# Attention in steps of one head pair of two batches instead of two head pairs of one batch

## The diff under test

A step now takes one head pair of two batches. Batches go through attention in pairs (`NSB` = 8 pairs of 512 tokens), a pair has `NS` = 8 steps, and a step has two units: the head pair in the first and in the second batch. The number of steps (64) and of units is the same. Projections and outputs have 512 moving columns; q of both batches goes to one bank (`QPS`), k to another (`KPS`), and ScalarE copies q, VectorE k. V is computed in units of 128 tokens by 512 features, two steps ahead (`v_unit`), and lies in X and in the space of the first weights (`wqk`). The high and the low part of Z have two buffers for one step each instead of a whole batch, the low part is subtracted on VectorE straight from PSUM, and the full copy is gone. The jobs of a batch are done for both at once, one for a step, over eight steps; the routing belongs to the pair just before instead of two before, and its last part (`route_final`, the scatter) stands in step 0 of the round after.

```diff
-NS = NPAIR // 2
+NS = NPAIR
+UNITS = 2 * NS
...
-        QKPS = SC[0]
+        QPS, KPS = SC[0]
...
 # GpSimd, batch
                 for s in range(NS):
-                    zb, zs = steps_back(b, s, 2)
-                    if s == 0 and valid(b - 2):
-                        route_rstd(pool, 1, b - 2)
-                    if s == 0 and valid(b + 1):
+                    if s == 1 and valid(b + 1):
                         prep_rstd(b + 1)
+                    if s == 4 and valid(b - 1):
+                        route_rstd(pool, 1, b - 1)
                     if valid(b):
                         normalise(b, 2 * s)
-                        normalise(b, 2 * s + 1)
-                    if s == 3 and valid(b - 2):
+                    if s == 0 and valid(b - 2):
                         pool.wait_ge(R[1]["x_done"], b - 1)
                         pool.wait_ge(R[1]["dest_ready"], b - 1)
-                    if valid(zb):
-                        z_low(zb, zs)
-                    if s == 3 and valid(b - 2):
+                    if valid(b):
+                        normalise(b, 2 * s + 1)
+                    if s == 0 and valid(b - 2):
                         route_scatter(pool, 1, 0)
...
 # ScalarE, batch
+                    if valid(tb):
+                        probT_even(tb, 2 * ts)
                     if valid(nb):
-                        qk_copy(nb, 2 * ns)
-                    if s == 3 and valid(b - 2):
-                        route_exp(1, b - 2)
+                        q_copy(nb, ns)
                     if valid(zb):
                         z_high(zb, zs)
...
+                    if valid(vb):
+                        v_copy(vb, vu)
+                    if s == 2 and valid(b + 1):
                         prep_hi(b + 1, 1 - par)
-                    if valid(zb):
-                        z_full(zb, zs)
+                    if s == 5 and valid(b - 1):
+                        route_tT(1, b - 1, [MB], TOK)
...
+                    if s == 6 and valid(b - 1):
+                        route_exp(1, b - 1)
...
 # VectorE
+            def z_low(b, s):
+                k = step_of(b, s)
+                dve.wait_ge(z_hi, k + 1)
+                nc.vector.tensor_tensor(zl[s % 2][:], Z[:], zh[s % 2][:].bitcast(F32), ALU.subtract).then_inc(z_lo, 1)
...
-                    if s == 0 and valid(b + 1):
+                    if s == 1 and valid(b + 1):
                         prep_stats(b + 1, 1 - par)
...
+                    if s == 4 and valid(b - 1):
+                        dve.wait_ge(o_added, b)
+                        route_stats(dve, 1, b - 1, x2)
+                        dve.wait_ge(R[1]["first"], b)
                     if valid(b):
                         maxima(b, 2 * s + 1)
                     if s == 0 and valid(b - 2):
-                        route_var(dve, 1, b - 2)
-                    if s == 0 and valid(b + 1):
+                        route_final(dve, 1, b - 2)
+                    if s == 1 and valid(b + 1):
                         prep_var(b + 1)
...
                     if valid(tb):
                         probT_odd(tb, 2 * ts)
-                    if s == 1 and valid(b + 1):
+                    if valid(zb):
+                        z_low(zb, zs)
+                    if s == 2 and valid(b + 1):
                         prep_lo(b + 1, 1 - par)
...
 # TensorE
+            def pe_project(b, s, par, o, hi, lo):
+                if s == 0:
                     pe.wait_ge(yT_lo, b + 1)
+                pair = slice(s * P, (s + 1) * P)
+                nc.tensor.matmul(o[:], hi[:, pair], yTh[par][:], start=True, stop=False)
+                nc.tensor.matmul(o[:], lo[:, pair], yTh[par][:], start=False, stop=False)
+                return nc.tensor.matmul(o[:], hi[:, pair], yTl[par][:], start=False, stop=True)
...
+            def pe_v(u, par):
+                half = slice((u // BT) * TOK, (u // BT + 1) * TOK)
+                t = slice((u % BT) * P, (u % BT + 1) * P)
+                nc.tensor.matmul(VPS[:], yTh[par][:, t], wvh[:, half], start=True, stop=False)
...
-                        pe_scores(b, 2 * s)
+                        pe_scores(0)
+                        pe.wait_ge(v_ready, min(k + 2, NV) if isinstance(b, int) else k + 2)
...
                         wait_mb_free(b)
-                        pe_scores(b, 2 * s + 1)
+                        pe_scores(1)
...
             pe_yT(0)
-            pe_qk(0, 0, 0)
-            pe_qk(0, 1, 0)
+            pe_q(0, 0, 0)
+            pe_k(0, 0, 0)
+            pe_v(0, 0)
+            pe.wait_ge(v_ready, 1)
+            pe_v(1, 0)
             run(pe, batch)
```

More of the change, by code:

```diff
@@ L25 @@
 NG = NT // GT
-BT = SEQ // P
+NSB = NB // 2
+TOK = 2 * SEQ
+BT = TOK // P
 EPS = 1e-5
@@ L505, in run @@
             batch(1, 1)
-            with eng.Fori(1, NB // 2 - 1) as k:
+            with eng.Fori(1, NSB // 2 - 1) as k:
                 batch(2 * k, 0)
                 batch(2 * k + 1, 1)
[L509 to L512, removed]
+            batch(NSB - 2, 0)
+            batch(NSB - 1, 1)
+            batch(NSB, 0)
+            batch(NSB + 1, 1)
         def seq(b):
@@ L756, in x_plus_y @@
                 act.wait_ge(c_aff, 2 * b + 2)
-                for j in range(BT):
+                for j in tiles:
                     ins = nc.scalar.activation(x1y[par][:, j, :], x1[par][:, j, :], ACT.Identity,
                                                bias=c_add[:, j:j + 1], scale=c_mul[:, j:j + 1])
-                ins.then_inc(x_plus_ya, 1)
+                if tiles[-1] == BT - 1:
+                    ins.then_inc(x_plus_ya, 1)
             def batch(b, par):
@@ L798, in _ @@
+                    if s == 6 and valid(b - 1):
+                        route_exp(1, b - 1)
+                    if s in (6, 7) and valid(b - 1):
+                        residual(1, b - 1, x2, range(2 * s - 12, 2 * s - 10))
             load_exp_table(2)
             prep_hi(0, 0)
-            qk_copy(0, 0)
+            q_copy(0, 0)
+            v_copy(0, 0)
+            v_copy(0, 1)
             run(act, batch)
@@ L1152, in middle @@
                     left.append(("o_back", -1))
+                if s == 5 and valid(b - 1):
+                    pe.wait_ge(R[1]["tok_done"], b)
+                    for j in range(BT):
+                        ins = nc.tensor.transpose(MB[:, j * P:(j + 1) * P], rt[1]("row", 0)[:, j, 0:D], ident[:])
+                    ins.then_inc(R[1]["tT_ps"], 1)
+                    left.append(("tT", -1))
+                if s == 6 and valid(b - 1):
+                    pe.wait_ge(R[1]["tT_ready"], b)
+                    for j in range(BT):
+                        ins = nc.tensor.matmul(LOGITS[:, j, :], rt[1]("tokT", 0)[:, j, :], gateT[:],
+                                               start=True, stop=True)
+                    ins.then_inc(R[1]["logit_ps"], 1)
+                    left.append(("logit", -1))
+                if s == 7 and valid(b - 1):
+                    pe.wait_ge(R[1]["hot_ready"], b)
+                    pe_ranks(1, 0, RANKS).then_inc(R[1]["rank_ps"], 1)
+                    left.append(("rank", -1))
             def batch(b, par):
@@ L1193, in batch @@
                         pe_transpose_probs(tb, 2 * ts + 1)
-                    if not valid(b) and valid(b - 1) and s == 3:
+                    if not valid(b) and valid(b - 1) and s == 4:
                         keep_busy(WAIT_NORM, SC[0][1], some_weights)
```

312 lines of the change are left out of this document (132 added, 180 removed).

## The program it belongs to

```
x = x + 0.5 * ffn(layernorm(x))      # 8 experts, top 1, capacity 256 tokens
x = x +       attn(layernorm(x))     # 16 heads of 64
x = x + 0.5 * ffn(layernorm(x))      # the same expert weights again

attn(x):  q, k, v = x @ w_q[h], x @ w_k[h], x @ w_v[h]       # per head h
          weights = softmax(q @ k.T / 8)                     # 256 x 256 per head and batch
          z = weights @ v
          return x + concat(z over heads) @ w_o
ffn(x):   t = layernorm(x) * gamma + beta
          logits = t @ gate.T;  expert = argmax;  weight = max of softmax
          rank = how many earlier tokens chose the same expert; kept if rank < 256
          return x + weight * (gelu(t @ wi[expert]) @ wo[expert])   # of the kept tokens
```

## Baseline

| what | value |
|---|---|
| median of three runs | 793.31 us |
| the profiled execution | 793.51 us, span of its instructions 791.4 us |
| TensorE busy | 705.6 us, 89% of the span |
| ScalarE busy | 531.8 us, 67% |
| VectorE busy | 501.7 us, 63% |
| GpSimd busy | 459.8 us, 58% |
| mean granted clock of TensorE | 0.956 of 2.4 GHz |
| DMA | 30.27 MB, mean 38 GB/s |

### Profiler output for the unedited kernel

The page is one execution under the profiler, slowest core; times in us unless marked ns, Lnnn a source line. Parts: engine busy times, 40 slices in busy tenths (PEclk is TensorE's granted clock), DMA queues, the critical chain, the costliest instruction groups (busy, mean ns, idle before and its releaser), DMA issues. The chain is left out here.

```text
span 791.4 us, 18074 instructions
## 1 busy us (share of the span) xinstructions
PE 705.6 (89%) x5674; PEld 579.5 (73%) x5674; DVE 501.7 (63%) x1512; ACT 531.8 (67%) x1630; POOL 459.8 (58%) x333
## 2 busy tenths in 40 slices
PE   6963988999999999999999999999999999996594
PEld 3832956887878787877777787878787878785294
DVE  7761526556685857676767667676767676765252
ACT  3750317878878787777868686969687878782131
POOL 4774534665574747474756575757565665744243
PEclk9575999999999999999999999999999999999897
DMA  8962520000000000000000000000000000000220
GB/s 242 334 192 60 152 73 8 2 7 9 8 22 9 20 7 20 7 20 7 24 0 23 0 18 3 13 4 13 4 13 2 13 4 8 3 9 8 63 82 24
DMA packets 37880, 30.27 MB, mean 38 GB/s; under 512 B 4394, under 2 KB 34813, under 8 KB 37840
## 3 DMA queue, kind: packets, MB, share of 16 engines
q1 hardware_dynamic: 32448, 23.14, 10.0%
q0 software_dynamic: 4096, 5.94, 2.2%
q10 hardware_dynamic: 1296, 0.69, 0.3%
HBM read 15.40 MB, written 18.97 MB: 43 GB/s over the span
## 5 line engine op out<-in xcount | busy, mean ns | idle before, releaser
L620 POOL TENSOR_TENSOR shared<-shared,rsum 128x1024 f32<-128x1024 f32 x128 | 239.6, 1892 | 178.4 <-DVE rsum L903 178.4
L728 ACT ACTIVATE shared<-SC,nbias 128x256 f32<-128x256 f32 x512 | 234.6, 481 | 115.6 <-DVE nbias L894 115.6
L894 DVE TENSOR_REDUCE nbias<-SC 128x2 f32<-128x512 f32 x256 | 160.3, 683 | 23.3 <-PE SC L1067 20.6
L1108 PE MATMUL Z<-X 128*64 128x256 f32 x1024 | 125.1, 386 | 22.0 <-DVE X L910 10.8
L1082 PE MATMUL PT<-ident,shared 128*128 128x128 f32 x1024 | 136.0, 275 | 5.4 <-ACT X L738 5.3
L1067 PE MATMUL SC<-QK 64*128 64x256 f32 x1024 | 127.9, 389 | 2.1 <-DVE QK L889 1.8
L1082 PEld LDWEIGHTS PT<-ident,shared 128*128 128x128 f32 x1024 | 114.7, 141 | 11.6 <-issue 9.0
L1108 PEld LDWEIGHTS Z<-X 128*64 128x64 f32 x1024 | 70.1, 137 | 69.4 <-issue 42.6
L910 DVE COPY X<-PT 128x512 f32<-128x512 f32 x128 | 87.9, 687 | 50.3 <-PE PT L1082 50.2
L1067 PEld LDWEIGHTS SC<-QK 64*128 64x128 f32 x1024 | 94.1, 186 | 21.3 <-issue 12.1
L728 ACT ACTIVATION_READ_ACCUMULATOR shared<-SC,nbias 128x1 f32 x512 | 109.2, 213 | 0.0
(11 more groups left out here) (155 smaller groups left out, 1502.3 us busy)
## 6 DMA issues: line engine op xcount, KB each, us to landing
disp<-empty SPq DMA_DIRECT2D x8, 516.0 KB, 6.2
wqk<-disp SPq DMA_DIRECT2D x12, 258.0 KB, 2.9
X<-in_x_dram SPq DMA_DIRECT2D x4, 512.0 KB, 6.8
ewo<-in_wo_dram SPq DMA_DIRECT2D x8, 256.0 KB, 6.8
x_dram<-shared SPq DMA_DIRECT2D x4, 512.0 KB, 7.7
X<-in_wi_dram SPq DMA_DIRECT2D x8, 256.0 KB, 6.0
shared<-x_dram SPq DMA_DIRECT2D x16, 128.0 KB, 2.0
out_dram<-r_row SPq DMA_DIRECT2D x16, 128.0 KB, 1.8
```

What stands on the lines that cost most here:

```text
L620: nc.gpsimd.tensor_tensor(v, v, bc(rsum[q][:], SEQ), ALU.mult).then_inc(prob_ready, 1)
L728: ins = nc.scalar.activation(prob[p % 4][:, h, c, :], SC[p % 2][h][:, c * SEQ:(c + 1) * SEQ], ACT.Exp, bias=nbias[p % 4][:, k:k + 1], accu ...
L894: nc.vector.tensor_reduce(nbias[p % 4][:, 2 * h:2 * h + 2], SC[p % 2][h][:].rearrange("p (c k) -> p c k", c=2), AX.X, ALU.max, negate=True ...
L1108: ins = nc.tensor.matmul(Z[DK * h:DK * h + DK, i * SEQ:(i + 1) * SEQ], V[:, j, (2 * p + h) * DK:(2 * p + h + 1) * DK], probT[i][h][:, j, : ...
```

## A guess before measuring

Attention was taken as bound by TensorE, with 27.2 us idle. From 793.5 us profiled, -15.4 for width, -25 for stalls, +1 for middle jobs and +4 for ends sum to -35.4; less 0.2, 758 us, range 746 to 780.

## On the chip

Faster: a run takes 3.6% less time than it did.

The changed kernel takes 765.47 us, the median of four runs (764.98 to 766.24), beside 794.03 us for the kernel before on the same chip. The ratio is 0.964, interval 0.9621 to 0.966. That is faster, inside the range, and 7.5 us above the forecast of 758.

The account below looks back on a forecast made before the run.

Parts of the forecast that it names:

- What bounds it: Attention is bound by TensorE, busy 567.61 of 594.80 us; it stands still for 27.2 us.
- The stall: Z matmuls wait about once a batch, behind r_exl's wait and r_rsel's hold; moving the routing chain wins 25 of 27.2 us.
- The width: Projections and output: 12 matmuls of 512 columns at 0.22 us replace 24 at 0.120, -15.4 us over 64 steps.
- 0.013 of the 0.120 belongs to the instruction: TensorE's 256-column matmuls: 0.107 us is columns, 0.013 instruction cost, paid once instead of twice when 512 wide.
- step proper: A TensorE step without stall or middle job: 8.69 us before, about 8.45 predicted after.
- Middle jobs: Batch jobs in the middle of TensorE's steps: only the rank matmuls grow, from 2 x 5 to 14, +1 us in all.
- The low part: Z's low part moves from GpSimd to VectorE: 0.69 us, ends at 8.55, last copy 0.8 into the next step, hidden.
- Ends: Before the first score, +4 us for two V groups and wider preparations; at the drain 0.
- no gain from width: Rival: 512-column matmuls cost 0.240 us, so the 15.4 us stay out and the time is 773; chance 0.12.
- The route chain still stalls: Rival: a routing operation falls under GpSimd's normalisations, 2.2 us in each of seven pairs, time 773; chance 0.12.
- The low part is held: Rival: GpSimd's normalisations hold VectorE's low part of Z, Z waits 0.7 in 62 steps, 801 and more; chance 0.06.
- Weight loads paid in full: Rival: halving TensorE's weight loads saves 1.28 us more a step, 80 us, time about 678; chance 0.02.

Follow-up runs that it names:

- e10: Kernel before in a straight line, only r_exl moved on ScalarE from behind the copy of q and k in step 3 to the end of step 2: 0.9621.
- e11: Kernel before with its loop kept, only r_exl moved to the end of step 2 on ScalarE: 0.9666.
- e2: Changed kernel with q, k and V in two halves of 256 columns, the output still at 512: 0.9713 of the kernel before.
- e8: Changed kernel in a straight line without a loop, q, k and V in halves of 256 columns: 0.9632 of the kernel before.
- e4a: Changed kernel with only the last part of the routing put back into step 7 between VectorE's two copies: 0.969 of the kernel before.
- e1: Changed kernel with attention written out straight, no loop and no jump back: 0.9597 of the kernel before.
- e4b: Changed kernel with the whole end of the routing put back, r_exl behind q's copy in step 7, the rest between VectorE's copies: 0.9918 of the kernel before.
- e5: Changed kernel with ScalarE's full copy of Z kept and VectorE subtracting two SBUF operands for the low part: 0.976 of the kernel before.

## Looking back

### Why the prediction was right, and which term was not

- *What bounds it.* Right: idle TensorE was the gain, 20 of its 27.2 us in the window of attention.
- *The stall.* Right in size and place. A pair of the kernel before without the stall takes 71.5 (e10) for 76.0; over the 64 steps it is 585.8 - 557.4 = 28.4 us where 25 were counted (26.2 with the loop kept, 585.8 - 559.6 in e11). r_rsel starts 3.57 into step 0 (3.65 was worked out) and takes 0.18. The cause was put down to two things, the wait and the hold; the second follows from the first. GpSimd's normalisations were put at 5.9 to 9.7 in the step and run from 5.20 to 8.95, so the margin was wider.
- *The width: the term that failed.* -15.4 us were counted, from 0.22 a matmul. The trace of the changed kernel has 0.233 (327.29 to 328.22, four of them); two of 256 columns cost 0.236 in e2 and 0.238 in the kernel before. The step that failed is "0.013 of the 0.120 belongs to the instruction": what lies over one column a cycle is nearly all paid by the column, as 0.233 over 0.213 shows; 0.003 to 0.005 belongs to the instruction. So 12 x 0.005 = 0.06 a step, 8.54 for the 8.60 of e10, 4 us at most; e8 gives 2.0 for nine of the twelve. The bound at 0 was the better end. The step proper was misread as well: 8.69 took the logits at 0.36, but steps without a job last 8.60, so that job costs 0.45.
- *The jump back.* Not in the sum at all: +4.1.
- *Middle jobs.* A pair's are 71.0 - 8 x 8.54 = 2.7, as much as two batches' before (71.5 - 8 x 8.60 = 2.7); +1 was counted.
- *The low part.* 0.692 for the 0.69 taken; it ends 8.24 into its step for 8.55, and the last copy 0.80 into the next, as worked out.
- *Ends.* Head +5.3 for +4. The drain gave 4.0 for 0; e4a puts 3.7 on the hold of r_rsel there, with the stand and the lower clock behind it.

So the 64 steps: 585.8, less 28.4 for the stall, less 4.6 for width and all else (557.4 to 552.8, e10 to e1), plus 4.0 for the jump: 556.8. With +5.3 and -4.0 at the ends the span is 27.6 shorter (791.4 to 763.8), where 35.4 were forecast for the program. That the number came within 7.5 us is in part luck. The width counted 10.8 too much (15.4 for the 4.6 that hold all else too), the jump was left out at 4.0 and the head was 1.3 short; against these stood 3.4 more from the stall, 4.0 from the drain and 1 for middle jobs that was not spent.

The rivals: *no gain from width* came nearest for its term, and 773 missed mostly because the stall and the drain gave more than counted. *The route chain still stalls* did not happen (no wait of r_den); with the chain put back, e4b shows its price, 16.0 in the steps for the 15 counted. *The low part is held* did not happen; e5 shows the condition under which it would have, and that 43 us was far too much for it. *Weight loads paid in full* would have taken 1.28 off each step; the step lost 0.06.

Of the signs named ahead, four held: no wait of r_den, r_rsel at 0.18, the low part at 0.69, TensorE over 99% busy from step 3 on (531.5 of 533.9 us up to the 64th first score). Two did not: the step proper is 8.54 for 8.45, and the matmuls 0.233 apart.

### What to carry to other kernels

A wait of an engine that is far from full is priced by what stands behind it in the queue: 2 us of VectorE waiting for a tiny operation held two reciprocals, these a GpSimd operation, that one the next small VectorE operation, and that a matmul. Before a kernel is rebuilt, move the one late producer by itself: here two moved lines gave 0.962 to 0.967, the rebuilt kernel 0.964, and in a straight line 0.960, the lowest measured, with an interval that overlaps that of the two lines. And where a loop body grows, look at the first matmuls behind its jump, and at the granted clock there.

### What the runs showed of the hardware

- A float32r matmul of 512 columns goes every 0.233 us, two of 256 every 0.236 (e2) to 0.238 (before), each with its own weight load: halving the instructions won 1 to 2%.
- A jump back is free with 1,214 records of TensorE in the body, and costs 2.7 to 9.2 us with over 2,000: 2.40 to 3.69 us of standing at first, and behind it, except in e5, a granted clock near 0.5 for a while.
- Small VectorE operations (2 to 32 elements a row, 0.16 to 0.18 us when nothing holds them) took up to 3.28 under GpSimd's normalisation and low part of Z. Which one is hit depends on tenths of a microsecond: in a straight line the kernel before passed the hold from r_rsel to r_over and won 6 us by it.
- Standing of 2.4 to 2.7 us was followed by the lower clock in some places and not in others: 0.53 behind 2.40 at the jump, 0.66 behind 2.70 in e4a's drain, but 1.00 behind 2.68 at e5's jump and behind 2.59 in e10's drain.
